# The low part of the stacked queries issued from the scalar engine's queue

## The edit

Of the three transfers per pair, SP issues the two of the high part, and now waits for ScalarE's QH alone. A new stage `queryl` on ScalarE, one slot behind `query`, waits for `keys_placed` and, for each half, for VectorE's QL, and issues the eight transfers of the low part. Counts on `pair_placed` stay 48 per tile and pair.

```diff
         place(at + QUERY_AT, ("query", t))
+        place(at + QUERY_AT + 1, ("queryl", t))
...
                 for f in range(KC):
                     sp.wait_ge(scalar_query, upto(scalar_query, key, f"q{f}"))
-                    sp.wait_ge(vector_query, upto(vector_query, key, f"q{f}"))
                     for c in range(4 * f, 4 * f + 4):
                         r = 32 * (c % 4)
-                        for j, part in enumerate((QH, QL, QH)):
+                        for j in (0, 2):
                             sp.dma_start(raw(QS[32 * j:32 * j + 32, c, :]),
-                                         raw(part[r:r + 32, f, :])).then_inc(pair_placed[c], 16)
+                                         raw(QH[r:r + 32, f, :])).then_inc(pair_placed[c], 16)
...
+            def query_low(key):
+                t = key[1]
+                act.wait_ge(keys_placed, 16 * 3 * PAIRS * (t // TPB + 1))
+                for f in range(KC):
+                    act.wait_ge(vector_query, upto(vector_query, ("query", t), f"q{f}"))
+                    for c in range(4 * f, 4 * f + 4):
+                        r = 32 * (c % 4)
+                        act.dma_start(raw(QS[32:64, c, :]), raw(QL[r:r + 32, f, :])).then_inc(pair_placed[c], 16)
```

More of the change, by code:

```diff
@@ L943, in _ @@
                      "keyx": keyx, "norm": norm, "low": low, "att": att, "prob": prob, "logit": logit, "qx": qx,
-                     "route": route, "z": hidden, "h": high, "gate": gate, "query": query, "row": row, "score": score,
+                     "route": route, "z": hidden, "h": high, "gate": gate, "query": query, "queryl": query_low, "row": row, "score": score,
                      "value": value, "out": outs}
```

## What the kernel has to compute

```python
xq  = _ada_ln(x_q, t_vec, Wss_q, bss_q)
xkv = _ada_ln(x_kv, t_vec, Wss_kv, bss_kv)
q = (xq @ Wq + bq).reshape(B, Lq, nh, dh)
kv = (xkv @ Wkv + bkv).reshape(B, Lkv, 2, nh, dh)
k = kv[:, :, 0]
v = kv[:, :, 1]
scores = jnp.einsum('bqhd,bkhd->bhqk', q, k) / jnp.sqrt(jnp.float32(dh))
attn = jax.nn.softmax(scores, axis=-1)
out = jnp.einsum('bhqk,bkhd->bqhd', attn, v).reshape(B, Lq, H)
return x_q + (out @ Wp + bp)
```

## Baseline

| | |
|---|---|
| median of two runs | 633.71 us |
| the profiled execution | 634.62 us |
| its span, first to last instruction | 632.4 us |
| TensorE matmul busy | 519.9 us, 82% |
| VectorE busy | 280.8 us, 44% |
| ScalarE busy | 197.8 us, 31% |
| GpSimd busy | 135.1 us, 21% |
| mean granted TensorE clock | 0.870 of full speed |
| query_stack<-queries_high, SP | 64 issues of 64 KB, 2.0 us to landing |
| query_stack<-queries_low, SP | 32 issues of 64 KB, 2.0 us to landing |

### One profiled run, no edit

One profiled execution on the slowest core, in us unless ns is written; L12 is line 12 of the kernel. 1 busy time (PEld: TensorE's weight loads), 2 busy tenths in 40 slices (PEclk: granted clock), 3 DMA queues, 4 the chain that ended last, 5 costly groups with the idle time before them and its releaser, 6 DMA issues.

```text
span 632.4 us, 7281 instructions
## 1 busy us (share of the span) xinstructions
PE 519.9 (82%) x2657; PEld 390.2 (62%) x2657; DVE 280.8 (44%) x674; ACT 197.8 (31%) x377; POOL 135.1 (21%) x117
## 2 busy tenths in 40 slices
PE   5776999997699999885698999975899998756655
PEld 4255888775478776651576766864668766644214
DVE  2235424734655303913564123837574206637015
ACT  1146132231522453111421553322313543010341
POOL 6001144130232333000111333211133133010020
PEclk9989789897789999788666999997899999765597
DMA  9960003100030000163230000021220000112000
GB/s 282 279 189 0 2 13 106 36 26 1 11 90 1 4 2 1 43 193 108 57 87 4 2 1 2 17 69 35 65 61 6 1 1 0 34 30 70 4 1 33
DMA packets 27786, 31.10 MB, mean 49 GB/s; under 512 B 6234, under 2 KB 22248, under 8 KB 27752
## 3 DMA queue, kind: packets, MB, share of 16 engines
q1 hardware_dynamic: 25384, 28.00, 15.9%
q0 software_dynamic: 896, 2.11, 1.1%
q10 hardware_dynamic: 1472, 0.54, 0.3%
HBM read 18.71 MB, written 2.10 MB: 33 GB/s over the span
## 4 chain that ended last, share of the span: by engine, by line
PE 66%; DVE 13%; DMA 6%; SPq 5%; ACT 4%; issue 2%; POOL 2%; POOLq 0%; DVEq 0%; ACTq 0%
PE hidden_banks L1435 7%; PE hidden_banks L1436 6%; PE hidden_banks L1437 6%; PE token_banks L1435 5%; DMA w_slices_odd<-L_xcond_e_w 4%; PE token_banks L1437 4%; PE token_banks L1436 4%; PE token_banks L1692 3%; SPq L733 3%; PE value_bank L1442 3%; DVE x_hat L968 3%; PE token_banks L1442 3%; PE value_bank L1771 3%; PE value_bank L1773 2%; PE score_banks L1755 2%
## 5 line engine op out<-in xcount | busy, mean ns | idle before, releaser
L1399 POOL TENSOR_TENSOR hidden_low<-hidden,hidden_high 128x512 fp32r<-128x512 f32 x56 | 72.1, 1287 | 198.9 <-ACT hidden_high L882 198.9
L1226 DVE SCALAR_TENSOR_TENSOR hidden<-hidden,hidden_banks 128x512 f32<-128x512 f32 x56 | 38.5, 687 | 155.1 <-ACT hidden L874 155.1
L874 ACT ACTIVATE hidden<-hidden_banks 128x512 f32<-128x512 f32 x56 | 33.5, 598 | 116.6 <-PE hidden_banks L1662 116.5
L1435 PE MATMUL token_banks<-expert_out_high,hidden_high 128*128 128x256 f32 x192 | 59.9, 312 | 5.2 <-POOL hidden_low L1399 5.2
L1437 PE MATMUL token_banks<-expert_out_low,hidden_high 128*128 128x256 f32 x192 | 55.0, 287 | 0.0
L1436 PE MATMUL token_banks<-expert_out_high,hidden_low 128*128 128x256 f32 x192 | 54.9, 286 | 0.0
L882 ACT CAST hidden_high<-hidden 128x512 fp32r<-128x512 f32 x56 | 34.6, 618 | 57.4 <-PE token_banks L1437 28.3
L1435 PE MATMUL hidden_banks<-normed_high,hidden_w_high 128*128 128x512 f32 x112 | 48.2, 431 | 0.2 <-issue 0.2
L1436 PE MATMUL hidden_banks<-normed_high,hidden_w_low 128*128 128x512 f32 x112 | 46.6, 416 | 0.0
L1437 PE MATMUL hidden_banks<-normed_low,hidden_w_high 128*128 128x512 f32 x112 | 46.4, 414 | 0.0
L1435 PEld LDWEIGHTS token_banks<-expert_out_high,hidden_high 128*128 128x128 f32 x192 | 37.2, 194 | 13.8 <-issue 8.1
(11 more groups left out here) (264 smaller groups left out, 1123.0 us busy)
## 6 DMA issues: line engine op xcount, KB each, us to landing
query_stack<-queries_high SPq DMA_DIRECT2D x64, 64.0 KB, 2.0
tokens<-x SPq DMA_DIRECT2D x4, 512.0 KB, 7.2
query_stack<-queries_low SPq DMA_DIRECT2D x32, 64.0 KB, 2.0
out<-tokens SPq DMA_DIRECT2D x8, 256.0 KB, 2.2
w_slices_odd<-L_xcond_e_w SPq DMA_DIRECT2D x4, 448.0 KB, 4.6
w_raw<-L_xcond_e_w POOLq DMA_DIRECT2D x3, 512.0 KB, 7.7
w_slices_even<-L_xcond_e_w SPq DMA_DIRECT2D x4, 384.0 KB, 3.3
hidden_w_raw<-L_xcond_e_w SPq DMA_DIRECT2D x3, 512.0 KB, 7.5
```

What stands on the lines that cost most here:

```text
L874: nc.scalar.activation(TB[:, k % 2, :], Z[:, k % 2, :], ACT.Tanh, scale=0.5).then_inc(scalar_z, 1)
L1226: v.scalar_tensor_tensor(out=TB[:, k % 2, :], in0=TB[:, k % 2, :], scalar=1.0, in1=Z[:, k % 2, :], op0=ALU.add, op1=ALU.mult).then_inc(vec ...
L1399: nc.gpsimd.tensor_tensor(SL[:, k % RING, :], TB[:, k % 2, :], raw(SH[:, k % RING, :]), ALU.subtract).then_inc(gpsimd_h, 1)
L1435: mm(out_, lh, rh, start=start, stop=False, skip_group_check=skip)
```

## Timing with the edit

Run time went up by 2.2%.

The changed kernel took 648.24 us, the median of 11 runs; the kernel before took 634.62 us in 10 runs beside it. The ratio is 1.0217, with a 95% interval of 1.017 to 1.0264: that the kernel is slower is clear, whether by over 2% is not. On another chip it was 649.02 against 639.52 us, ratio 1.0135 (1.0088 to 1.0183). The change costs time: 13.6 us between the medians of one comparison, 9.5 us in the other (8.6 by its ratio).

A forecast was written before the change was run, and what follows sets the result against it. TensorE's order was taken to bound most of the span, SP's issuing queue only tile 3. Terms 4.0 + 4.55 + 4.0 + 1.1 - 2.95 = +10.7 us on the median 633.7 gave 644.4 us, range 639 to 649.5.

The forecast's parts named there:

- ScalarE's issues hold its order: In every tile, ScalarE's eight issues hold up the work behind them, 8 x 0.635 = 5.1 us (4.2 to 5.5).
- Tile 0, +4.0: First tile: the issues delay L874, then VectorE's L1226 and TensorE's fifth `most`; nothing takes the delay up, +4.0 us.
- Tile 1, +4.55: Second tile: issues between the probs of token blocks 0 and 1 delay transposes, `most` and the first hidden matmul, +4.55 us.
- Tile 2's stall, +4.0: Third tile: same order as in the first, L874 and the fifth `most` are delayed behind the issues, +4.0 us.
- Tile 2's clock, +1.1: Third tile, after the fifth `most`: a long gap puts 2.2 us of TensorE work at half clock, +1.1 us.
- Tile 3, -2.95: Last tile: two queues outpace VectorE, which then sets the pace, so the transposes start 2.95 us earlier.
- Sum: +10.7: Whole kernel: 4.0 + 4.55 + 4.0 + 1.1 - 2.95 us, added to the median of 633.7, gives 644.4 us; chance 0.66.
- the likeliest case: Whole kernel: a measured time within 2% of the kernel before, given 0.72; slower by more than 2% got 0.26.
- Rival 1: Whole kernel: the queue was the bound and ScalarE's idle share absorbs the issues, not slower, 630.3 us; chance 0.06.
- Rival 2: All tiles: SP's and ScalarE's issues take turns, each costing two issues' time; 10.8 us more, 655.3 us; chance 0.07.
- Rival 3: After the three long gaps, more half-clock work, or issues of 0.69 us: +3 to +4.5, about 648 us; chance 0.12.
- Rival 4: Issues at 0.53 us, no clock loss in tile 2, a later TensorE wait absorbs a microsecond: 639.8 us; chance 0.09.

The follow-up runs named there:

- the two kernels with SP's new order: Against the kernel before, SP issues both high parts of a pair first: 636.3 us; the same plus ScalarE issuing low parts of pairs 1 to 7 in tile 3: 631.3 us.
- GpSimd: Against the changed kernel, all eight low parts are issued from GpSimd's queue instead of ScalarE's, with semaphores of their own: 628.98 us, ratio 0.9854 to the kernel before.
- tile 3 alone: Against the kernel before, ScalarE issues the low parts in the last tile only, SP all 24 transfers in the others: 638.01 us, ratio 0.995.
- the late half: Against the changed kernel, ScalarE issues only the low parts of pairs 4 to 7, three slots later: 634.93 us, ratio 0.9914 to the kernel before.
- the half dose: Against the changed kernel, ScalarE issues only the four low parts of the second half, SP the rest: 641.92 us, ratio 1.0087 to the kernel before.

## Looking back

### Why the prediction was right or wrong

**ScalarE's issues hold its order: right.** Eight took 5.22 us in tile 0 and 5.10 in tile 3, 5.1 was taken; eight copies of the same length, with no transfer moved, cost the same within 0.6 us in each of tiles 0 to 2. What stands ahead of the issues still ran beside them (last section); what stands behind them did not.

**Tile 0, +4.0: right.** L874 +4.08 and the fifth `most` +4.07. The stretch to max_high grew by 38.7 - 34.8 = 3.9, and nothing took it up. (The changed kernel's first trace has 39.8.)

**Tile 1, +4.55: the place right, the size uneven.** The step "With the issues, 316.2 to 321.3" took all eight issues as standing between the probs; six did, and the next L851 came 4.2 us later and not 5.1. The wait of the transposes is there (4.32 us behind probs), and the first hidden block came 22.3 us after the first queries_high, 17.4 in before: +4.9. max_high was +6.5, later hidden blocks +4.3, and the next tile's first queries_high +3.2 to +3.5 against kernels whose tile 1 is untouched (143.1 against 139.6 and 139.9). Before's first trace has 138.3, against which it is +4.8. The clock moves within the tile. Windows, 21 us from 19.7 us after the tile's first queries_high, of the changed kernel and then of before's second trace (length, busy of PE, PEld, DVE, ACT, POOL with counts, granted clock, DMA share, GB/s):

```profile
337.00:347.00 10.00, 9.31 (x36) 8.28 (x35) 2.79 (x10) 1.32 (x3) 1.11 (x1) 0.50 0.00 0
347.00:352.00 5.00, 5.00 (x17) 4.02 (x18) 2.40 (x7) 0.14 (x1) 0.16 (x1) 0.65 0.00 0
352.00:358.00 6.00, 3.63 (x19) 2.64 (x18) 3.30 (x7) 1.66 (x3) 1.26 (x1) 1.00 0.02 4
```

```profile
326.60:336.60 10.00, 8.03 (x27) 6.17 (x26) 5.91 (x19) 1.94 (x4) 1.27 (x1) 0.66 0.00 0
336.60:341.60 5.00, 3.86 (x12) 2.92 (x12) 1.89 (x5) 0.59 (x1) 1.26 (x1) 0.54 0.01 3
341.60:347.60 6.00, 6.00 (x30) 5.05 (x28) 0.69 (x1) 1.52 (x3) 1.30 (x1) 0.81 0.06 11
```

Both have a stretch at or near the half level (0.50 and 0.54), but the changed kernel has it in 10 us of which TensorE is busy 9.31, and before in 5 us of which it is busy 3.86. Behind it the changed kernel has the full clock and before 0.81. That fits a delay that is larger at max_high and smaller later. I had no term for it, and no run takes the clock apart from the stall.

**Tile 2's stall, +4.0: right.** L874 came 5.90 us after L865 instead of 1.82, and the next tile's first queries_high was 117.1 us behind the tile's own, against 113.5 and 113.6: +3.6 (before's first trace, with more of the clock: 112.0).

**Tile 2's clock, +1.1: the level came, the reason given for it did not hold.** The step was "I take it to go as in tile 0: 2.2 us of work at the half level cost 1.1 more". In the changed kernel the clock there was indeed near the half level, but so it was in before's second trace. Windows at the place of the earlier trace rows, 1.86 us behind the start of the fifth `most`, of the changed kernel and then of before's second trace:

```profile
478.26:480.46 2.20, 2.20 (x7) 1.79 (x7) 1.07 (x3) 0.00 (x0) 1.28 (x2) 0.55 0.00 0
```

```profile
460.61:462.81 2.20, 2.20 (x6) 1.72 (x6) 1.08 (x3) 0.00 (x0) 0.18 (x1) 0.50 0.39 94
```

Before's second trace had 0.50 with a gap of 0.35 us ahead, not of 5. Of seven traces without a long gap there, four had 1.00 in this window (before's first, the two kernels with SP's new order, GpSimd) and three had 0.50 (before's second, tile 3 alone, the late half), so the difference that the earlier trace rows show between tile 0 and tile 2 does not follow from the gaps of 1.32 and 0.34. The term was read from a single execution. The changed kernel's 39.9 is 6.4 above before's first trace and 3.6 above its second, 36.3, and of the second the stall alone accounts.

**Tile 3, -2.95: right in mechanism, too small.** Measured: 22.0 to 18.4, -3.6. VectorE set the pace as predicted. The step that was mis-sized is "from 564.85 on", the end of L909: ScalarE's queue issued its first transfer at 579.83, 0.06 us after that L909 started at 579.77. So the first `most` came 581.94 - 577.53 = 4.41 us after the tile's first queries_high, where 566.9 - 561.91 = 4.99 was predicted: 0.58 of the missing 0.6. VectorE's pace of 0.386 us instead of 0.39 makes up for the rest.

**Sum: +10.7 forecast, +8.1 or +11.1 by the tiles.** Counted from a tile's first queries_high to its last hidden block, the changed kernel's second trace is later than before's second by 3.9, 4.2 and 3.6 us in tiles 0 to 2, and tile 3 is 3.6 shorter: +8.1. Against before's first trace, on which the forecast was built, tile 2 is 6.4 later, and the sum is +11.1. The two second traces differ by more in their spans, 644.5 - 630.8 = 13.7 us. Of the 5.6 us outside of the tiles' sum, 3.1 lie ahead of tile 0's first queries_high (171.4 against 168.4 us), where nothing was changed and where the traces of all kernels range from 168.4 to 177.0; 3.5 lie between tile 0's last hidden block and tile 1's first queries_high (59.4 against 55.9), where before's own first trace has 59.4; between the same points of tiles 1 and 2 the changed kernel is 1.0 shorter. No run shows that the change has a part in these. So that the medians' +9.5 and +13.6 us lie around +10.7 is in part luck. The forecast of 644.4 was 3.8 us below 648.24, inside the range, but the likeliest case was put within 2% and the first comparison lies at 2.2%, the second at 1.4%.

**The rivals.** Rival 1 (ScalarE's idle share absorbs the issues) falls: the kernel moved in tiles 0 to 2 alone is 2% slower. Its point of decision, less than 1.1 us of issues, was sound: the place three slots later has the room, and there it holds. Rival 2 (queues in each other's way, 655.3 us) falls by the issue rows, the one long pair one slot earlier aside. The Trainium skill's page Perfetto Trace Analysis (section DMA Instruction — HWDGE) tells of a descriptor generator locked for one sequencer at a time; between SP's queue and ScalarE's this case's rows show no such lengthening, 0.591 and 0.612 us. Rival 3 (more of the clock, 648 us) gave the time nearest to the first comparison. Its mechanism has some truth: max_high of tile 1 was 2 us later than the stall alone makes it, and the half dose lost 0.8 us in tile 0 at a lower clock. In the changed kernel's second trace the delay in tiles 0 and 2 stayed at that of the stall, against before's second trace. No run parts this rival from the forecast by the total time. Rival 4 (partly absorbed, issues of 0.53) was off in the issue's length: eight in 5.10 to 5.22 us are 0.64 to 0.65 each.

### What to carry to other kernels

An issue takes from the engine that makes it its own length, here 0.5 us on GpSimd and 0.6 on SP and ScalarE, so read the slack of the next instruction on that engine and not its idle share: the same four issues lengthened a tile by 2.3 us at one place and by 0.2 at another. The Trainium skill's page DMA: Bandwidth & Descriptors (section Issuing engines are not separate DMA queues) says that several issuing engines save only the sequencer's time; that saving was worth 2.9 us here, in the one tile where the queue was the limit, and each of the three other tiles paid more than that on ScalarE. GpSimd, which had been idle for 7.85 us where the issues came, made the same gain in tile 3 without the loss. Take a clock term from no single trace.

### What the runs showed that was not expected

A transfer in ScalarE's queue went out while the instruction ahead of it was still running: 0.06 us after the start of an L909 of 0.69 us (tile 3), 0.06 after L865 (tile 0), 0.07 after the cast in the late half. In tile 1 the first of the eight went out even ahead of the two instructions that stand before it in ScalarE's order, L851 and L852 (at 321.53), and the second ahead of L852:

```profile
320.92 0.51 ACTq L919 DMA_DIRECT2D query_stack<-queries_low  x1
321.24 0.40 ACT L851 ACTIVATE probs<-exps,softmax_small 128x128 f32<-128x128 f32 x1
321.46 0.62 ACTq L919 DMA_DIRECT2D query_stack<-queries_low  x1
```

The compute instruction behind the issues waited until they were done.

One issue can be far longer than the others: SP's longest was 1702 ns beside a median of 591 (1713 and 1722 in the two traces of the kernel before, so it isn't the change's), and ScalarE's 2285 ns when moved one slot earlier, with one of SP's at 1.98 us ending at the same time. No cause was tried.

GpSimd's issues of the same transfer were the shortest, 0.498 us, and their landings the longest, 2.6 us:

```profile
query_stack<-queries_low POOLq DMA_DIRECT2D x32, 64.0 KB, 2.6
```
